# Writing a converted weight unit back after its first use instead of its last, in a fused QKV, attention and 4-bit FFN kernel

**Profile.** One profiled execution on the slowest core, in us unless ns is written; L12 is line 12 of the kernel. 1 busy time (PEld: TensorE's weight loads), 2 busy tenths in 40 slices (PEclk: granted clock), 3 DMA queues, 4 the chain that ended last, 5 costly groups with the idle time before them and its releaser, 6 DMA issues.

```text
span 6973.0 us, 53964 instructions; the slowest of 8 cores (6948.9 to 6973.0 us)
## 1 busy us (share of the span) xinstructions
PE 3800.9 (55%) x17600; PEld 1604.6 (23%) x17600; DVE 1350.4 (19%) x2259; ACT 1230.4 (18%) x1664; POOL 272.6 (4%) x518
## 2 busy tenths in 40 slices
PE   0444455555526676546553667555562567655655
PEld 0211222222212222222211223222221222222222
DVE  3000002223330001223332000222323000122233
ACT  2000002222230001232223000222223000122222
POOL 0000000000000000000000000000000000000000
PEclk9777765566757886557665888556775778655767
DMA  2344440022221221002321222001232222100322
GB/s 70 91 121 124 129 111 6 6 72 102 93 91 73 97 85 36 6 12 103 109 100 60 85 97 81 6 6 62 91 108 86 79 89 85 48 6 6 108 101 80
DMA packets 146717, 508.58 MB, mean 73 GB/s; under 512 B 68100, under 2 KB 68308, under 8 KB 97302
## 3 DMA queue, kind: packets, MB, share of 16 engines
q0 software_dynamic: 62128, 378.23, 17.0%
q1 hardware_dynamic: 52840, 72.35, 3.0%
q10 hardware_dynamic: 31488, 54.56, 2.1%
HBM read 458.34 MB, written 84.03 MB: 78 GB/s over the span
## 4 chain that ended last, share of the span: by engine, by line
PE 43%; DMA 19%; DVE 13%; ACT 11%; issue 9%; ACTq 4%; DVEq 0%; SPq 0%; POOL 0%; POOLq 0%
PE pf L461 13%; PE pAB L461 9%; PE pAB L872 6%; PE pf L872 6%; ACT wring L843 5%; DMA wring<-wbq 4%; DVE Mb L614 4%; ACTq L563 4%; PE pAB L672 3%; ACT Et L716 3%; DMA wring<-wq 3%; PE pV L689 2%; DMA qtb<-qt 2%; DVE dqs L824 2%; DMA qg_sh<-Mt_s 2%
## 5 line engine op out<-in xcount | busy, mean ns | idle before, releaser
L461 PE MATMUL pf<-wring,xnT 128*128 128x512 bf16 x3072 | 887.7, 460 | 910.9 <-DMA wring<-wbq 321.0
L872 PE MATMUL pf<-wring,xnT 128*128 128x512 bf16 x2048 | 713.2, 511 | 507.1 <-ACT wring L843 507.1
L716 ACT ACT_TABLE_LOAD x64 | 82.1, 1283 | 3594.8 <-PE pAB L672 3594.8
L461 PE MATMUL pAB<-wring,xnT 128*128 128x512 bf16 x3072 | 678.7, 379 | 0.0
L461 PEld LDWEIGHTS pf<-wring,xnT 128*128 128x128 bf16 x3072 | 343.3, 114 | 1453.5 <-issue 1233.9
L843 ACT ACTIVATE wring<-dqs 128x2048 bf16<-128x2048 int32 x256 | 488.8, 1909 | 586.0 <-DVE dqs L821 265.0
L595 PE MATMUL pAB<-k_sh,qg_sh 8*128 8x128 bf16 x2048 | 317.9, 285 | 348.5 <-DMA k_sh<-k_rm 332.6
L672 PE MATMUL pAB<-qg_sh,k_sh 9*128 9x128 bf16 x2048 | 369.9, 286 | 191.0 <-DMA qg_sh<-Mt_s 171.0
L872 PEld LDWEIGHTS pf<-wring,xnT 128*128 128x128 bf16 x2048 | 228.9, 119 | 985.8 <-issue 898.1
L872 PE MATMUL pAB<-wring,xnT 128*128 128x512 bf16 x2048 | 452.5, 379 | 0.0
L716 ACT ACTIVATE Et<-pAB 128x256 bf16<-128x256 f32 x1024 | 385.6, 384 | 261.4 <-PE pV L689 205.8
(11 more groups left out here) (95 smaller groups left out, 1606.4 us busy)
## 6 DMA issues: line engine op xcount, KB each, us to landing
qtb<-qt POOLq DMA_DIRECT2D x128, 1024.0 KB, 5.1
wring<-wbq POOLq DMA_DIRECT2D x96, 1024.0 KB, 6.6
wring<-wq POOLq DMA_DIRECT2D x32, 1024.0 KB, 11.6
xt<-xin SPq DMA_DIRECT2D x16, 2048.0 KB, 7.7
wbq<-wring ACTq DMA_DIRECT2D x32, 1024.0 KB, 4.6
xr<-xin POOLq DMA_DIRECT2D x128, 256.0 KB, 6.0
out<-cmbU SPq DMA_DIRECT2D x128, 256.0 KB, 2.0
wring<-wbk POOLq DMA_DIRECT2D x24, 1024.0 KB, 6.5
```

Source lines behind the costliest of these rows:

```text
L461: ins = e.matmul(banks[m], xnT_ap(k, m), wring[:, slot * 512:(slot + 1) * 512], start=(jj == 0 and half == 0 and k == half * 16), stop=False)
L716: i2 = e.activation(dst, src, AF.Exp, scale=INVSQ)
L872: ins = e.matmul(banks4[m], xnT_ap(k, m), wring[:, slot * 512:(slot + 1) * 512], start=(k == 0), stop=(k == 31))
```

**Timings so far.**

| | us |
|---|---|
| median of 3 runs | 6978.79 (6975.34 to 7044.14) |
| the profiled execution | 6975.34 |
| span of its slowest core | 6973.0 |
| span of the 8 cores | 6948.9 to 6973.0 |
| PE busy, of the span | 3800.9 (55%) |
| DVE busy | 1350.4 (19%) |
| ACT busy | 1230.4 (18%) |

**Task.**

```python
xn = _layernorm(x, axis=-1)
# attention: a separate 32 x 8 score matrix for every token, over its heads
q = jnp.einsum('bse,edh->bsdh', xn, Wq) + bq        # Wq: 4096 x 128 x 32
k = jnp.einsum('bse,edh->bsdh', xn, Wk) + bk        # Wk: 4096 x 128 x 8
v = jnp.einsum('bse,edh->bsdh', xn, Wv) + bv
...
scores = jnp.einsum('bsdh,bseh->bsde', q, k) / np.float32(np.sqrt(D))
attn = jax.nn.softmax(scores, axis=-1)
out = jnp.einsum('bsde,bseh->bsdh', attn, v)
# FFN: weights of 4 bits, with a scale and a zero for each output, and a LoRA of rank 16
W = _dequantize(qweight, scales, zeros)
base = jnp.einsum('bsi,oi->bso', xn, W)
lora = jnp.einsum('bsr,or->bso', jnp.einsum('bsi,ri->bsr', xn, lora_A), lora_B) * SCALING
x = x + out.reshape(x.shape) + base + lora
```

**Patch.** A new semaphore, `we`, is raised by TensorE in chunk 0 at the last matmul of each unit at m = 0. The write-back of a unit waits for this semaphore, and no longer for the unit's last matmul at m = 3. The waits of the loads are as they were.

```diff
@@ write-back, ScalarE's queue, chunk 0
                     def qkv_wb(e, u0=u0, nunits=nunits):
                         for ug, dst, srcslots in wb_units[u0:u0 + nunits]:
-                            gh, gv = unit_done[ug]
-                            e.wait_ge(gh, gv)
+                            e.wait_ge(sem["we"].h, ug + 1)
                             e.dma_start(out=dst, in_=srcslots).then_inc(sem["wbk"].h, 16)
@@ QKV matmuls, TensorE
                                                    wring[:, slot * 512:(slot + 1) * 512],
                                                    start=(jj == 0 and half == 0 and k == half * 16),
                                                    stop=False)
+                                    if c == 0 and m == 0 and k % 8 == 7:
+                                        sem["we"].inc(ins)
                                     if m == MT - 1 and k % 8 == 7:
                                         sem["wc"].inc(ins)
```

More of the change, by code:

```diff
@@ L146, in build_program @@
                  "ogs vogt qtl dqx dqc ffn1 ev1 ffn2 vt2 cmb xrl sr bzr_ out su "
-                 "sug t7 e7 vch scs bzl wbk").split()
+                 "sug t7 e7 vch scs bzl wbk we").split()
         sem = {n: S(nc, ctx, "s_" + n) for n in names}
```

**Outcome.** Run time went down by 3.3%.

The changed kernel took 6772.68 us, median of 12 runs (6762.25 to 6816.47), against 7011.78 us (6975.34 to 7058.29) of 12 runs of the kernel before beside it: a ratio of 0.9668, 95% interval 0.9636 to 0.9699. A second set on another occasion gave 0.9692 (0.9667 to 0.9718). Runs in which one half of the chip was held at a lower clock are left out of every ratio. The two medians are 239.1 us apart, the two quickest executions 213.1 (6975.34 and 6762.25).

A forecast was written before the change was run, and what follows sets the result against it. The prediction took chunk 0's serial QKV loop of matmuls, write-back and loads as the bound: each gap shrinks by about 10 us, and 23 of them give 230 us. It predicted 6750 us, with a range of 6695 to 6810.

The forecast's parts named there:

- The loop before: QKV stage of chunk 0: serial 15.5 us matmuls, 5.5 us write-back, 0.6 us issue, 11.7 us loads; next pair after 34.0 us.
- The first load: In a pair of chunk 0's QKV stage: issued at about 11.2 us instead of 21.6, after the earlier write-back.
- The second load: In the same pair: meets its other wait, the last use of the slot it overwrites, at 13.8 us.
- The end of the loads: In the same pair: 11.7 us for two loads from 11.7 gives 23.4 us; some delay makes it about 24.3.
- The number of gaps: QKV stage of chunk 0: 24 pairs, so 23 gaps on the path, each about 10 us shorter, 230 us.
- The shared memory: Eight cores share memory: write-backs of one stretch others' pairs of loads from 11.7 to over 20 us, ending at 6960 us.
- The clock: TensorE in chunk 0's QKV stage: still starts each pair slowly, since it idles for 9 us.

**Why the prediction was right.**

The forecast was 6750 us, with a range of 6695 to 6810; the median measured was 6772.68 us.

**The main cause.** In chunk 0 a pair of weight units was multiplied, then written back, then the next pair was loaded, one after the other. The change lets the write-back start after the first of four token tiles. That shortened the period of a pair from 34.6 to 25.2 us and the QKV stage of chunk 0 from 812.4 to 598.8 us (means of 8 cores); these 214 us are nearly all of the 215.4 us between the profiled executions of the kernel before (6973.0 us) and of the changed kernel on its second occasion (6757.6 us). With the semaphore raised but the write-back still waiting for the last tile, the kernel took 0.9997 times as long as before. With the write-back started one, two or three tiles later than in the change, the period was 27.8, 31.2 and 34.6 us.

**Two parts of the gain.** With early write-backs but both loads of a pair held back and issued together, the period was 28.4 us. So, taken in this order, 6.2 us of the 9.4 are the write-back taken off the chain, and 3.2 us are the first load starting ahead of the second, under the matmuls. The 6.2 us are a sum: the first load was issued 6.9 us earlier in the pair (14.9 instead of 21.7 us: mostly the 5.5 us of the write-back and the last eight matmuls, 1.7 us, which the loads no longer wait for), and the loads took 0.7 us longer. In the kernel with the write-backs one tile later, which also issues both loads together at 14.9 us, the period was 27.8 us, so the split is known to about 0.6 us.

**The loop before: right.** The prediction read a serial loop of 15.5 us of matmuls, 5.5 us of write-back, 0.6 of issue and 11.7 us of two loads. Its terms add up to 33.3 us where the chain has 34.0: from the end of the write-back to the second load's issue it has 1.1 us and not 0.6, and 0.2 us more at the joints. The three parts are in the chain one after the other, and starting the write-back one and two tiles earlier shortened the period by 3.3 and another 3.5 us, about one tile (3.5 us) each time.

**The first load: right.** It was forecast to be issued 11.2 us into a pair. The changed kernel's two traces show 10.9 to 11.8 us on all 8 cores.

**The second load: right in kind, 1.1 us early in size.** It was said to meet its other wait, the last use of the slot it overwrites, at 13.8 us. It is issued at 14.9 us (mean of the cores in the second profile): the matmuls of a pair take 15.9 us on average and not the 15.5 of the one pair that was read, and the issue takes some 0.6 us behind the matmul that releases it. It then takes 10.3 us until the next pair starts, which makes 25.2 us where 24.3 was forecast.

**The end of the loads: partly a guess that went well.** The forecast put both loads at 11.7 us from 11.7 us on, which ends at 23.4, and added 0.9 us for some delay of the second, which no row gave. Measured from the first load's issue to the next pair's start were 13.9 us, which is 1.7 us and not 0.9 more than the 12.2 us of the sum without it. With nothing added the sum would have given a time near 6735 us, within the range too.

**The number of gaps: a little too simple.** The prediction took 23 gaps at 10 us, 230 us. Twenty-two of them gave 9.4 us. The first gave 7.5 (30.3 to 22.8 us), as one of the two units of the second pair is already in the ring, which holds three. 22 x 9.4 + 7.5 is 214 us. Against the 6978.79 us that the forecast started from, that makes 6765; the prediction said 6750, and the median of 12 runs was 6772.68.

**The shared memory: no.** The strongest way to no gain was said to be that write-backs of some cores stretch the loads of others from 11.7 to over 20 us. From the first load's issue to the next pair's start it is 13.9 us now and was 12.8 before (means of 8 cores), though the second load is now issued 3.6 us after the first instead of 0.55 us.
The Trainium skill, page "DMA: Bandwidth & Descriptors", section Specifications, gives about 358 GB/s as the limit of memory for one core. An estimate by that figure is 11.7 us for the 4.19 MB of float32 that two loads read, and the trace agrees where both are issued together behind a write-back: 11.66 us from the second load's issue in the kernel before. Where the first load was held back with early write-backs, the same bytes took 12.96 us on the core that was read.

**The clock: as said.** The forecast was that TensorE would still start each pair slowly after its wait. In the pair of the changed kernel that was read, it had idled for 8.56 us before; the granted clock was 0.62 on average over the first 17 matmuls (part of them at 1.2 GHz) and 1.00 behind them (2.4 GHz). In the kernel before, after 18.5 us of idleness, it was 0.52 over the first 9 matmuls of a pair and 1.00 behind them. The matmuls of a pair take 16.0 us before and 15.9 us in the second profile of the changed kernel, so the shorter waits gave next to nothing back there.
That agrees with the Trainium skill, page "TensorE: Matmul & The Clock Gate", section "What's actually happening", which has the clock at one of two levels, 1.2 GHz behind idleness and 2.4 GHz when busy.

**What to carry to other kernels.**

A copy that only reads a buffer can start when the buffer is complete, not when its last reader is done; if a later load waits for the copy, this moves the copy from the chain to beneath the work. Before crediting it with its own length, look for what the freed load waits for next: here one of two loads could start earlier still, and the other met its wait for the last use of its slot and was issued at 14.9 us of a pair whose matmuls take 15.9. Moving the start of the copy tile by tile, and watching whether the period follows by one tile each time, shows which of the two waits is the one that counts.

One wait was left as it is: the first load of a pair overwrites a unit that was last used one pair earlier, and it waits here for both write-backs of the present pair, because the write-backs are counted in one semaphore. Whether a load that waited for the write-back of its own slot alone would gain more wasn't tried.

**What the runs showed that was not expected.**

From the issue of the second of two loads issued together to the next pair's start it took 11.9 to 12.4 us where they were issued right behind the write-backs (the kernel before and the one with write-backs two tiles later, each a core's mean of 19 pairs) and 12.8 to 13.0 us with early write-backs and the first load held back, on all 8 cores. In the kernel with write-backs one tile later the loads are issued at about the same time in the pair (the first at 14.2 to 15.2 us, against 14.7 to 15.0 with the held load), and there it was 11.9 to 12.3 on seven cores and 12.8 on one. What differs is that in the held kernel the DMA engines stand idle between the write-backs and the loads (a DMA share of 0.00 over 4 us of the pair at 501.51 us on core 2). Whether that makes the loads longer by nearly 1 us, or how the loads of different cores fall together does, wasn't tried; it stays open.

The changed kernel's first profile is 53 us longer than its second (6810.9 and 6757.6 us) with the same stage of chunk 0 to within 7 us. The mean granted clock of its slowest core was 0.680 against 0.697, and TensorE was busy for 3865.3 us against 3786.6. So the first profile of each kernel would have shown a gain of 162 us, or 2.3%, where the runs beside each other show 3.1 to 3.3%.
